# A decoder layer with two attentions: scaled probability rows and head pairs in one strip

**Trace summary.** How to read it: one execution, slowest core, us unless ns; L and a number is a source line. 1 busy time by engine, 2 the same in 40 slices (tenths; PEclk the granted TensorE clock), 3 DMA queues, 4 the chain that set the end, 5 groups by cost and what they waited for, 6 DMA issues and landing times.

```text
span 1148.2 us, 25135 instructions
## 1 busy us (share of the span) xinstructions
PE 1063.4 (93%) x8626; PEld 849.5 (74%) x8626; DVE 1025.3 (89%) x3157; ACT 799.6 (70%) x1983; POOL 515.3 (45%) x774
## 2 busy tenths in 40 slices
PE   7678799999999999999999999999999999989797
PEld 6445587878777777777878787877777787767685
DVE  1799999999999999999999999999999999999310
ACT  3345587786968687786968777686968778685632
POOL 2323245373545445363544536354544536344323
PEclk9768899999999999999999999999999999999899
DMA  3070000000000000000000000000000000000000
GB/s 113 23 302 14 1 23 2 26 2 15 13 13 15 1 27 1 27 2 13 15 6 23 2 27 1 26 2 13 16 1 27 1 27 2 6 2 5 1 5 5
DMA packets 11790, 24.28 MB, mean 21 GB/s; under 512 B 2216, under 2 KB 8336, under 8 KB 11408
## 3 DMA queue, kind: packets, MB, share of 16 engines
q1 hardware_dynamic: 11216, 14.26, 4.3%
q10 hardware_dynamic: 448, 8.41, 1.8%
HBM read 20.83 MB, written 1.84 MB: 20 GB/s over the span
## 4 chain that ended last, share of the span: by engine, by line
DVE 49%; PE 35%; issue 12%; ACT 3%; SPq 1%; DMA 1%; DVEq 0%; POOL 0%; POOLq 0%; ACTq 0%
DVE topn L698 19%; DVE left L706 19%; PE y_ps L898 13%; PE z_ps L819 6%; PE s_ps L819 4%; PE g L819 4%; PE t_ps L884 3%; DVE top L692 3%; DVE left L702 2%; PE g L870 2%; DVE nmax_self L716 1%; PE g L912 1%; PE g L835 1%; DVE gate L759 1%; PE g L930 1%
## 5 line engine op out<-in xcount | busy, mean ns | idle before, releaser
L706 DVE MATCH_REPLACE8 left<-topn,left 128x375 f32<-128x375 f32 x672 | 353.2, 533 | 0.0
L698 DVE MAX8 topn<-left 128x8 f32<-128x375 f32 x672 | 344.4, 540 | 4.1 <-issue 0.2
L358 POOL TENSOR_TENSOR e_all<-e_all,e_left 128x375 f32<-128x375 f32 x224 | 216.5, 988 | 95.4 <-ACT e_left L454 95.3
L898 PE MATMUL y_ps<-ew_s,hid 128*112 128x256 f32 x1024 | 238.6, 382 | 0.0
L898 PEld LDWEIGHTS y_ps<-ew_s,hid 128*112 128x112 f32 x1024 | 175.7, 178 | 39.3 <-issue 5.2
L437 ACT ACTIVATE pT<-t_ps 125x384 f32<-125x384 f32 x224 | 113.3, 506 | 103.9 <-PE t_ps L884 102.1
L884 PEld LDWEIGHTS t_ps<-ident,e_all 128*125 128x125 f32 x672 | 97.9, 194 | 83.4 <-issue 69.4
L884 PE MATMUL t_ps<-ident,e_all 128*125 128x128 f32 x672 | 127.5, 300 | 24.8 <-ACT pT L437 17.4
L377 POOL TENSOR_TENSOR hid<-hid,gate_bc 128x448 f32<-128x448 f32 x128 | 141.4, 1137 | 12.1 <-ACT gate_bc L437 12.0
L351 POOL TENSOR_TENSOR nmax<-top,minus_one 128x2 f32<-128x2 f32 x112 | 21.6, 192 | 266.6 <-DVE top L692 264.8
L462 ACT ACTIVATE e_all<-s_ps,nmax 128x375 f32<-128x375 f32 x224 | 117.4, 586 | 25.9 <-DVE left L702 25.9
(11 more groups left out here) (138 smaller groups left out, 1485.9 us busy)
## 6 DMA issues: line engine op xcount, KB each, us to landing
ew_s<-in_ew ACTq DMA_DIRECT2D x2, 4096.0 KB
ctxT_s<-in_ctxT SPq DMA_DIRECT2D x16, 375.0 KB, 3.0
x0T<-in_xT SPq DMA_DIRECT2D x16, 112.0 KB, 2.2
x<-in_x SPq DMA_DIRECT2D x16, 112.0 KB, 2.0
out_x<-xo SPq DMA_DIRECT2D x16, 112.0 KB, 1.9
wqkv_s<-in_wqkv SPq DMA_DIRECT2D x1, 512.0 KB, 4.3
wqkv_s<-in_wqkv SPq DMA_DIRECT2D x1, 256.0 KB, 4.4
wk_s<-in_wk SPq DMA_DIRECT2D x1, 256.0 KB, 5.4
```

The lines of the kernel that those rows point to most:

```text
L358: nc.gpsimd.tensor_tensor(e_all[p][:, j, :], e_all[p][:, j, :], e_left[:, j, :], ALU.subtract)\
L698: found[j] = step(nc.vector.max(topn[:, j, :], left[p][:, j, :]))
L706: ins = nc.vector.match_replace(left[p][:, j, :], topn[:, j, :], left[p][:, j, :], LOWEST)
L898: last = nc.tensor.matmul(y_ps[0:T, 0:D], hid[:, e, c, :], ew2_s[:, e, c, :], start=False, stop=(e == NE - 1 and c == HC - 1))
```

**Old kernel.**

| What | Value |
|---|---|
| Median of 3 runs | 1155.22 us (1148.47 to 1155.88) |
| The profiled execution's own time | 1149.91 us |
| Its span in the trace | 1148.2 us |
| TensorE busy | 1063.4 us, 93% |
| VectorE busy | 1025.3 us, 89% |
| ScalarE busy | 799.6 us, 70% |
| GpSimd busy | 515.3 us, 45% |
| Chain that ended last | VectorE 49%, TensorE 35%, issue 12%, ScalarE 3% |

**Computes.**

```python
# self-attention, 16 heads of 16 (the window of 128 covers all 112 tokens)
attn = softmax(q @ k.T * 16 ** -0.5)
x = layernorm(x + (attn @ v) @ W_proj.T + b_proj)
# cross-attention: softmax over the 32 largest of 375 scores
topk_scores, idx = top_k(Q @ K.T / 4, 32)
context = softmax(topk_scores) @ V[idx]
x = layernorm(x + context @ Wo.T + bo)
# experts
logits = silu(t @ rw1 + rb1) @ rw2 + rb2
w = softmax(logits masked to its 2 largest)
eh = silu(t @ ew1[e] + eb1[e]);  y = t + sum_e w[e] * (eh @ ew2[e] + eb2[e])
x = layernorm(x + y)
```

**Change tried.** The 32 largest scores are now kept (`top`) rather than each round's eight alone. ScalarE exponentiates those 32 with a sum (`sum_top`), GpSimd inverts the sums, ScalarE scales the rows of exponentials (`scale_all`), and GpSimd multiplies them with `left`, in which a taken place holds -MARK and any other its score; the copy of the product to `attT` multiplies by -1/MARK. In self-attention the exponential gives the sum, VectorE inverts all sums at once, and GpSimd scales the rows (`norm_self`). Two heads share a strip of 32 rows: values lie in 32-wide windows with zeros, and the odd head adds to what the even head wrote. `oT`, `heads_back`, `normalize` and the second turn are gone, and several steps have other places in the program order. The core of the diff:

```diff
-            nc.gpsimd.memset(v_s[:, :], 1.0).then_inc(consts, 1)
+            nc.gpsimd.memset(v_s[:, :], 0.0).then_inc(consts, 1)
...
+        def store_heads(values, src):
+            slots = values.rearrange("p (m w) -> p m w", w=HW)
+            heads = src.rearrange("p (m e d) -> p m e d", e=2, d=HD)
+            nc.scalar.activation(slots[:, :, 0:HD], heads[:, :, 0, :], ACT.Copy)
+            return nc.scalar.activation(slots[:, :, QUAD:HW], heads[:, :, 1, :], ACT.Copy)
+        def window(h):
+            first = HW * (h // 2) + HD * (h % 2)
+            return slice(first, first + QUAD)
...
+            def invert_sums(seq, s):
+                p = (seq.par + s) % 2
+                pool.wait_ge(den_ready, seq.at(TILES, 2 * s + 2))
+                nc.gpsimd.tensor_tensor(rden[p][:, :], den[p][:, :], minus_one[:, :], ALU.pow).then_inc(rden_ready, 1)
+            def keep_top(seq, s, j):
                 p = (seq.par + s) % 2
-                for j in range(2):
-                    pool.wait_ge(e_left_ready, seq.at(TILES, 2 * s + j + 1))
-                    nc.gpsimd.tensor_tensor(e_all[p][:, j, :], e_all[p][:, j, :], e_left[:, j, :], ALU.subtract)\
-                        .then_inc(p_ready, 1)
+                pool.wait_ge(all_taken, seq.at(TILES, 2 * s + j + 1))
+                pool.wait_ge(scaled, seq.at(TILES, 2 * s + j + 1))
+                nc.gpsimd.tensor_tensor(e_all[p][:, j, :], e_all[p][:, j, :], left[p][:, j, :], ALU.mult)\
+                    .then_inc(p_ready, 1)
+            def norm_self(A, g):
...
+                pool.wait_ge(rden_self_ready, A.at(1, 1))
+                nc.gpsimd.tensor_tensor(e_self[:, at, :], e_self[:, at, :],
+                                        rden_self[:, at].unsqueeze(2).to_broadcast([P, n, T]), ALU.mult).then_inc(p_self_ready, 1)
...
-            def exp_left(seq, s):
+            def sum_top(seq, s):
                 p = (seq.par + s) % 2
                 for j in range(2):
-                    act.wait_ge(all_taken, seq.at(TILES, 2 * s + j + 1))
-                    wait(act, p_ready, seq.at(TILES, 2 * s + j - 1))
-                    nc.scalar.activation(e_left[:, j, :], left[p][:, j, :], ACT.Exp, bias=nmax[p][:, j:j + 1])\
-                        .then_inc(e_left_ready, 1)
+                    act.wait_ge(all_found, seq.at(TILES, 2 * s + j + 1))
+                    nc.scalar.activation(e_top[:, j, :], top[p][:, j, :], ACT.Exp, bias=nmax[p][:, j:j + 1],
+                                         accum_out=den[p][:, j:j + 1]).then_inc(den_ready, 1)
+            def scale_all(seq, s):
+                p = (seq.par + s) % 2
+                act.wait_ge(rden_ready, seq.at(PAIRS, s + 1))
+                for j in range(2):
+                    act.wait_ge(s_drained[j], seq.at(PAIRS, s + 1))
+                    nc.scalar.activation(e_all[p][:, j, :], e_all[p][:, j, :], ACT.Copy, scale=rden[p][:, j:j + 1]).then_inc(scaled, 1)
...
-                        if C:
-                            exp_left(C, PAIRS - 1)
-                    elif B:
-                        exp_left(B, s - 1)
+                    last_pair = (C, PAIRS - 1) if s == 0 else (B, s - 1)
+                    if last_pair[0]:
+                        sum_top(*last_pair)
...
                     if B:
                         exp_all(B, s)
+                    if last_pair[0] and s in (0, 2, 3, 4):
+                        scale_all(*last_pair)
...
-                            evacuate("z", C, "pv", [(oT[:, :], z_ps[:, 0:HG * T])])
+                            is_filled(act, "z", C, "pv")
+                            nc.scalar.activation(attT[:, :, :], two(z_ps), ACT.Copy, scale=-1.0 / MARK).then_inc(z_drained, 1)
...
                             nc.scalar.activation(r1z[:, :, :], r1z[:, :, :], ACT.Silu).then_inc(silu_r1, 1)
+                        if B:
+                            scale_all(B, 5)
+                        if C:
                             silu(C, 0)
...
                 if k == 0:
-                    wait(dve, e_left_ready, B.at(TILES, 2 * (s - 1)))
+                    wait(dve, p_ready, B.at(TILES, 2 * (s - 1)))
...
-                        if at == (2, 1) and C:
-                            normalize("z", C, "co")
...
+                        if at == (3, 0) and A:
+                            is_drained(dve, "g0", A, "sc2")
+                            is_drained(dve, "g1", A, "sc3")
+                            nc.vector.reciprocal(rden_self[:, :], den_self[:, :]).then_inc(rden_self_ready, 1)
...
-                        if at == (4, 0) and A:
-                            normalize("g1", A, "ao")
...
+            def pv(C, c, odd):
+                for n in range(KCH):
+                    for q in range(QUADS):
+                        h = HPC * c + 2 * q + odd
+                        last = nc.tensor.matmul(z_ps[QUAD * q:QUAD * q + QUAD, T * c:T * c + T],
+                                                vx[C.par][:, VW * n:VW * n + VW][:, window(h)], pT[:, n, T * h:T * h + T],
+                                                start=(not odd and n == 0), stop=(odd and n == KCH - 1))
                 return last
...
                     if s == 3:
                         if D_:
                             down(D_, range(6, 7))
-                        if A:
-                            self_pv(A)
...
-                        if C:
-                            is_drained(pe, "z", C, "pv")
-                            may_fill(pe, "z", C, "co")
-                            heads_back(z_ps).then_inc(z_filled, 1)
...
                     if s == 3:
+                        if A:
                             self_probs(A, 0)
                             self_probs(A, 1)
...
                         if A:
-                            is_drained(pe, "g1", A, "ao")
-                            may_fill(pe, "g0", A, "aoT")
-                            turn(g0, att).then_inc(g0_filled, 1)
+                            self_pv(A)
```

More of the change, by code:

```diff
@@ L23 @@
 ROUNDS = TOPK // 8
-HV = HD + 1
 QUAD = 32
 QUADS = P // QUAD
-HG = NH // QUADS
-SPILL = QUAD - HV
+HEADS2 = NH // 2
+HW = QUAD + HD
+VW = HEADS2 * HW
 PARTS = 3
@@ L35 @@
 LOWEST = -3.0e38
-G0_USES = ["qk", "sc0", "sc2", "pt0", "pt2", "pv", "aoT", "k0", "v01"]
-G1_USES = ["v", "sc1", "sc3", "pt1", "pt3", "ao", "proj", "k1", "x1T", "q", "v2"]
-G2_USES = ["coT", "x2T", "up0", "up2", "up4", "up6"]
+MARK = 2.0 ** 96
+G0_USES = ["qk", "sc0", "sc2", "pt0", "pt2", "pv", "k0", "v01"]
+G1_USES = ["v", "sc1", "sc3", "pt1", "pt3", "proj", "k1", "x1T", "q", "v2"]
+G2_USES = ["x2T", "up0", "up2", "up4", "up6"]
 SELF_ORDER = [0, 7, 1, 8, 2, 9, 5, 12, 4, 11, 3, 10, 6, 13]
 TILE_ORDER = [0, 2, 4, 6, 1, 5, 3, 10, 8, 12, 7, 9, 11, 13]
-Z_USES = ["pv", "co", "wo", "r1", "up1", "up3", "up5", "up7"]
+Z_USES = ["pv", "wo", "r1", "up1", "up3", "up5", "up7"]
 Y_USES = ["logits", "wT", "wbcA", "wbcB", "y"]
@@ L139, in decoder_kernel @@
         pT_self = sb("pT_self", [T, ROWS])
-        rden, att = sb("rden", [T, NH]), sb("att", [T, D])
+        den_self, rden_self = sb("den_self", [P, TILES]), sb("rden_self", [P, TILES])
         attT = sb("attT", [P, DC, T])
@@ L146, in decoder_kernel @@
         kT = [sb(f"kT{p}", [P, DC, NK]) for p in range(2)]
-        vx = [sb(f"vx{p}", [KC, KCH * NH * HV + SPILL]) for p in range(2)]
-        oT = sb("oT", [P, HG * T])
-        top1 = [sb(f"top1_{p}", [P, 2, 8]) for p in range(2)]
+        vx = [sb(f"vx{p}", [KC, KCH * VW]) for p in range(2)]
+        top = [sb(f"top_{p}", [P, 2, TOPK]) for p in range(2)]
+        e_top = sb("e_top", [P, 2, TOPK])
+        den = [sb(f"den{p}", [P, 2]) for p in range(2)]
+        rden = [sb(f"rden{p}", [P, 2]) for p in range(2)]
         nmax = [sb(f"nmax{p}", [P, 2]) for p in range(2)]
@@ L382, in iteration @@
                 for s in range(PAIRS):
+                    last_pair = (C, PAIRS - 1) if s == 0 else (B, s - 1)
                     if B:
                         negate_max(B, s)
+                    if last_pair[0]:
+                        invert_sums(*last_pair)
+                    if s == 1 and D_:
+                        gate_hidden(D_, 0)
+                    if s == 3 and C:
+                        rstd(1, C)
+                    if s == 4 and D_:
+                        rstd(2, D_)
+                    if last_pair[0]:
+                        keep_top(*last_pair, 0)
+                        keep_top(*last_pair, 1)
                     if s == 0:
-                        if C:
-                            keep_top(C, PAIRS - 1)
                         if D_:
@@ L393, in iteration @@
                                 expand(qd_self, q_self, c, qd_self_ready)
-                    elif B:
-                        keep_top(B, s - 1)
                     if s == 1 and D_:
-                        for e in range(SILU_FIRST):
+                        for e in range(1, SILU_FIRST):
                             gate_hidden(D_, e)
@@ L402, in iteration @@
                     if s == 3:
```

(114 more changed lines are left out.)

50 lines of the change are left out of this document (26 added, 24 removed).

**Effect.** New time over old: 1.032, so slower.

The changed kernel takes 1187.32 us (median of four runs, 1186.86 to 1188.60), the kernel before 1154.67 us on the same footing: the recorded ratio is 1.032, 95% interval 1.0291 to 1.0348, and the quotient of these two medians 1.028. It is slower, above the 1120 to 1167 us of the prediction.

A forecast was written before the change was run, and what follows sets the result against it. VectorE was taken to bind in five of seven stages, with waits through TensorE in stages 2 to 4. Saving 1.2 us per sequence less 0.3 given back, 0.9 x 16 = 14 us, gave 1141 us, range 1120 to 1167.

The forecast's parts named there:

- What VectorE and TensorE lose: Behind the attentions, per sequence: VectorE a net 1.2 us from two divisions, TensorE 2.1 us from eight oT and four att transposes.
- What ScalarE and GpSimd pay: Scaling, split value stores and sums read out: 4 to 5 us more ScalarE work, 8 us more on GpSimd.
- What is given back: Longer hand-offs through ScalarE return 0.3 of VectorE's 1.2 us per sequence, leaving 0.9 x 16 = 14 us gained.
- The way named for a slower end: VectorE waits some 2 us per sequence at gate and pair 5's scores: 13 us lost, 1168 us; slower by over 1%, 0.20.
- TensorE should not hold VectorE back: With the transposes of oT and att gone, TensorE loses 2.1 us per sequence, so it would not delay VectorE.
- the unbroken run of ScalarE that reaches the gate's exponentials: From 611.71 to 621.45 ScalarE has no gap and VectorE waits for its end; one more scaling, 1.1 us, enters.

**Why the prediction was wrong.**

- **What VectorE and TensorE lose.** The prediction took 1.2 us a sequence off VectorE, for the two divisions behind the attentions. Both went, but its busy time fell by only 0.56 us. Other instructions of VectorE changed their length, as other work of GpSimd's came to stand beside them: the normalizing subtract and multiply of 112x256, twice a sequence, took 728 ns on average in place of 404, and a copy of 112x2 509 in place of 169; the gate's division took 231 in place of 705, and the product ahead of it 156 in place of 377. The eight transposes and four turns left TensorE, but they saved less than the 2.1 us forecast: at full clock, with three of the scalings narrowed, TensorE was busy for 62.64 us of a period in place of 63.66.
- **What ScalarE and GpSimd pay.** ScalarE was to take 4 to 5 us and GpSimd 8 us more a sequence; it was 5.2 and 8.0.
- **What is given back: the step that failed.** The prediction let the longer hand-offs give back 0.3 of 1.2 us a sequence. VectorE's wait for scores rose from 0.45 to 3.9 us, so a sequence took 68.11 us in place of 65.40. The way named for a slower end, 2 us a sequence at the gate's softmax and at the scores of the sixth pair, was of the right kind, too small and at the wrong places: VectorE waited 2.97 us for the scores of the second pair and 0.77 for the fourth. At the gate it was idle in neither kernel, though the prediction had it wait there: the exponentials ended 1.2 us before VectorE used them, and 0.6 us after the change.
- **"TensorE should not hold VectorE back".** The removed transposes made this look safe. TensorE held it back all the same, by being idle: at one copy by ScalarE its gap grew from 0.79 to 1.77 us, and behind that the granted clock fell from 2.4 to 1.2 GHz, so 32 products took 5.56 us in place of 3.89. The prediction had found the unbroken run of ScalarE that reaches the gate's exponentials, and counted only a wait at the gate, not what TensorE waits for on the way; it had no term for the clock.

The main cause of the slowdown is that ScalarE, in its unbroken run of the seventh stage, comes 1.17 us later to a copy for which TensorE waits: TensorE stands idle for 1.77 us in place of 0.79, and its clock is halved behind that gap. Three numbers carry it. With 1.19 us of copies that nobody reads added to the kernel before in that run, and nothing else of the change, it took 1193.4 against 1153.2 us, a loss as large as the change's, with a gap of 1.97 us and the clock halved behind each one. With the gap filled by products that nobody reads, so that only the clock is kept up, the changed kernel took 1167.3 us in place of 1187.3: the half clock is 20 us. With the scalings of the sixth, seventh and first pair narrowed to one column, all waits kept and most of these rows left unscaled, it took 1151.1 us, as fast as the kernel before (ratio 0.9994): another 16 us.

Three things limit this. The 16 us are not divided further: two of the three narrowed scalings stand in that run, the third in ScalarE's next one, and it was not narrowed alone. Reordering the run so that the copies came first left the time at 1189.1 us: the gap came back in the next stage, which fits a run with too much work wherever the copy stands, but does not show it apart from another chain of waits. And narrowing the four scalings of the other pairs, with the gap unchanged, also gained 18 us, down to 1169.0: by estimate 8 us because the clock then fell in 7 sequences of 12 where it had fallen in 11, and 10 us (0.6 us a sequence, with a fall and without) for shorter hand-offs. The scalings of the middle stages, with their hand-offs to GpSimd, therefore cost time too, but they are the lesser part.

**What to carry to other kernels.**

Work that moves from a saturated engine to one at 70% is not free: look for the stretch in which the receiving engine runs without a gap, and count every engine that waits for a result from within it. Where TensorE is one of them, price the idle gap twice, once for the wait and once for the slower clock that may come behind it. When an experiment removes a wait, look in its trace for where the same gap came back before reading its time as a verdict.

**What the runs showed of the hardware.**

- **The clock behind a short gap.** TensorE was about 90% busy, and a gap of under two microseconds still cost it the clock. Gaps of 0.79 us (before) and 1.14 us had no fall behind them in the middle 800 us; gaps of 1.50 us had one behind 8 of 12, gaps of 1.76 to 1.84 us behind 11 of 12, 7 of 12 and 6 of 12, and gaps of 1.97 us behind 12 of 12. In the kernel with four scalings narrowed, equal gaps of 1.77 us with and without a fall gave periods of 67.49 and 65.85 us: a fall costs 1.64 us there, and 1.6 and 1.1 us in the two kernels with ScalarE's run reordered (68.1 and 66.6 us; 68.0 and 66.9). The Trainium skill (TensorE: Matmul & The Clock Gate, What's actually happening) says that the window in which activity is watched runs free of the kernel, so that it matters where in it the work comes; the unequal outcome of equal gaps agrees with it.
- **VectorE instructions that last as long as GpSimd's beside them.** Here the normalizing instruction of VectorE, and the GpSimd work beside it (four instructions, 0.95 us the full-width ones), of the kernel after:

```profile
540.56 1.05 DVE L798 TENSOR_SCALAR x<-x,ln_mv,ln_rs 112x256 f32<-112x256 f32 x1
```

```profile
540.52 3.29 POOL L387 TENSOR_TENSOR e_self<-e_self,rden_self 128x448 f32<-128x448 f32 x4
```

  It takes 1.05 us where it takes 0.40 elsewhere, and ends 0.15 us behind the GpSimd instruction that started just ahead of it. The gate's division went the other way: 0.71 us in the kernel before, beside GpSimd's subtraction of 128x375, and 0.23 in the kernel after, beside its power of 128x2. The search instructions take 0.53 to 0.54 us on average in both kernels. The Trainium skill (GPSIMD Engine Reference, Specifications) says that GpSimd shares its SBUF interfaces with VectorE, with contention for VectorE's instructions in a two-port mode or with two inputs in SBUF. That fits these rows; which mode these instructions ran in, and what they take with GpSimd's work away, no run here shows.
- **Small prices.** A sum read out of ScalarE is an instruction of its own, 0.22 us on average behind a 0.34 us exponential of 32 columns; the rows overlap, and the next exponential starts 0.09 us behind the start of the read (516.10 and 516.19 us). GpSimd's power of a 128x2 tile takes 0.70 us, its product of the same size 0.19.
